# Layer 1 experts on the routed pairs only, through a sorted buffer in DRAM, with the shared expert's products in the attention steps

**Profile.** One profiled execution on the slowest core, in us unless ns is written; L12 is line 12 of the kernel. 1 busy time (PEld: TensorE's weight loads), 2 busy tenths in 40 slices (PEclk: granted clock), 3 DMA queues, 4 the chain that ended last, 5 costly groups with the idle time before them and its releaser, 6 DMA issues.

```text
span 1207.9 us, 23002 instructions
## 1 busy us (share of the span) xinstructions
PE 1117.7 (93%) x8048; PEld 895.4 (74%) x8048; DVE 697.5 (58%) x1847; ACT 434.4 (36%) x969; POOL 357.7 (30%) x487
## 2 busy tenths in 40 slices
PE   5879898998989899898789999999999999999998
PEld 2446566675757567575588888889898998989887
DVE  3835648373665727475447764655656466565644
ACT  1333232533424343433234433333333333333332
POOL 0421331423223231413225532232233232222322
PEclk9769789896989969898889999999999999999999
DMA  9012000000000000000060000000000000000000
GB/s 358 16 73 110 8 1 7 7 5 6 4 7 4 1 5 4 7 5 8 23 220 10 6 14 1 6 13 4 13 4 13 0 4 13 4 13 0 10 5 9
DMA packets 13237, 30.83 MB, mean 26 GB/s; under 512 B 1603, under 2 KB 11075, under 8 KB 11910
## 3 DMA queue, kind: packets, MB, share of 16 engines
q1 hardware_dynamic: 13190, 30.22, 7.2%
HBM read 27.56 MB, written 2.13 MB: 25 GB/s over the span
## 4 chain that ended last, share of the span: by engine, by line
PE 79%; DVE 11%; issue 4%; ACT 3%; POOL 1%; DMA 1%; DVEq 0%; POOLq 0%; SPq 0%; ACTq 0%
PE psum L1289 31%; PE psum L1348 15%; DVE minus_max L1043 7%; PE psum L1515 4%; PE psum L1599 3%; PE psum L1499 3%; PE psum L1520 2%; PE psum L1449 2%; PE psum L1356 2%; PE psum L1276 1%; PE psum L1614 1%; PE psum L1502 1%; PE psum L1570 1%; PE psum L1543 1%; PE psum L1295 1%
## 5 line engine op out<-in xcount | busy, mean ns | idle before, releaser
L539 POOL TENSOR_TENSOR hid_low<-hid,hid_high 128x256 fp32r<-128x256 f32 x264 | 198.8, 753 | 614.2 <-ACT hid_high L657 614.2
L657 ACT ACTIVATE hid_high<-hid 128x256 fp32r<-128x256 f32 x264 | 109.9, 416 | 256.0 <-DVE hid L1150 216.5
L1144 DVE SCALAR_TENSOR_TENSOR hid<-hid,psum 128x256 f32<-128x256 f32 x200 | 83.8, 419 | 180.7 <-ACT hid L774 177.2
L1043 DVE TENSOR_REDUCE minus_max<-psum 128x2 f32<-128x512 f32 (+1 forms) x192 | 119.2, 683 | 28.5 <-PE psum L1454 20.6
L1289 PE MATMUL psum<-hT_ffn_high,moe_high_b 128*128 128x256 f32 x544 | 125.0, 311 | 0.0
L774 ACT ACTIVATE hid<-psum 128x256 f32<-128x256 f32 x200 | 75.9, 380 | 115.5 <-PE psum L1289 101.5
L583 POOL TENSOR_SCALAR_AFFINE_SELECT probs<-probs 128x512 f32<-128x512 f32 x128 | 80.2, 638 | 108.0 <-ACT probs L739 70.8
L739 ACT ACTIVATE probs<-psum 128x1024 f32<-128x1024 f32 x64 | 65.5, 1024 | 125.3 <-PE psum L1515 125.0
L1289 PE MATMUL psum<-hT_ffn_high,moe_low_b 128*128 128x256 f32 x544 | 109.6, 283 | 0.0
L1289 PE MATMUL psum<-hT_ffn_low,moe_high_b 128*128 128x256 f32 x544 | 109.5, 283 | 0.0
L1111 DVE COPY ctx_raw<-psum 128x256 f32<-128x256 f32 x64 | 27.1, 423 | 141.7 <-PE psum L1502 141.7
(11 more groups left out here) (207 smaller groups left out, 2475.2 us busy)
## 6 DMA issues: line engine op xcount, KB each, us to landing
setup_area<-in_wmod SPq DMA_DIRECT2D x2, 1536.0 KB, 11.1
moe_raw_a<-in_moe SPq DMA_DIRECT2D x1, 3072.0 KB, 12.3
moe_raw_b<-in_moe SPq DMA_DIRECT2D x2, 1536.0 KB, 20.0
moe_raw_b<-in_moe SPq DMA_DIRECT2D x2, 1152.0 KB, 19.4
w_raw<-in_w SPq DMA_DIRECT2D x1, 2048.0 KB, 18.7
gate_b_attn<-gate_rows SPq DMA_DIRECT2D x16, 128.0 KB, 2.9
setup_area<-in_wo SPq DMA_DIRECT2D x1, 2048.0 KB, 8.2
gate_b_ffn<-gate_rows SPq DMA_DIRECT2D x16, 128.0 KB, 3.2
```

The lines of the kernel that those rows point to most:

```text
L539: po.tensor_tensor(HL[i][:, :], HB[i][:, :], HH[i][:, :].bitcast(F32), ALU.subtract)\
L657: nc.scalar.activation(HH[i][:, :], HB[i][:, :], ACT.Copy).then_inc(s[high], 1)
L1043: dve.tensor_reduce(to, B_MAX[gg].rearrange("p (r t) -> p r t", r=REP if u == 0 else 2), AX.X, ALU.max, negate=True).then_inc(s["max_done" ...
L1144: dve.scalar_tensor_tensor(hid, hid, 1.0, bank[:, 0:T], ALU.add, ALU.mult)\
```

**Starting point.**

| what | value |
|---|---|
| median of 3 runs | 1210.7 us (1207.53 to 1213.32) |
| the profiled execution | 1209.67 us; its span in the trace 1207.9 us |
| TensorE busy | 1117.7 us (93%), 8048 matmuls |
| VectorE busy | 697.5 us (58%) |
| ScalarE busy | 434.4 us (36%) |
| GpSimd busy | 357.7 us (30%) |
| DMA | 30.83 MB, mean 26 GB/s |
| chain that ended last | TensorE 79%, VectorE 11%, issue 4%, ScalarE 3% |

**Task.**

```python
scores = jax.nn.softmax(x @ gate_w.T, axis=-1)             # 2048 x 16
topk_w, topk_ids = lax.top_k(scores, TOP_K)                # TOP_K = 6
topk_w = topk_w / (topk_w.sum(-1, keepdims=True) + 1e-20)
combine = jnp.einsum('tk,tke->te', topk_w, jax.nn.one_hot(topk_ids, E))
def body(acc, ew):                                         # over the 16 experts
    w13_e, w2_e, c_e = ew                                  # 352 x 256, 256 x 176
    y = _swiglu(x, w13_e, w2_e)                            # silu(g) * u @ w2.T
    return (acc + c_e[:, None] * y, None)
out, _ = lax.scan(body, jnp.zeros_like(x), (w13, w2, combine.T))
out = out + _swiglu(x, sw13, sw2)                          # the shared expert
```

**Patch.** In layer 0, ScalarE's queue fills a DRAM buffer of rows (16 experts x 2048 rows of 1152 bytes) with a padding row, one eighth per sequence. Layer 1 then has two stages.

In the first, the attention part of sequence t runs in eight steps, beside norm, routing and shared expert of sequence t - 1. The shared expert is cut into items of 128 tokens x half of its units, 4 per sequence, 32 in all, each started in every second step. Routing ranks each chosen pair within its expert; GpSimd writes each token's row (its 256 features, its index, its weights) six times into the DRAM buffer with indirect DMAs, 12 per sequence. The shared expert's results go to two DRAM buffers of sums.

In the second, a table gives the expert and first row of each of 112 tiles of 128 rows (12288 pairs / 128 + 16). Each tile is loaded, transposed, split in high and low, multiplied by its expert's gate and up (6 products of 128 x 352), weighted, transposed back in two parts of 88 units, multiplied by the down weights (6 products of 88 x 256), and added into a buffer of sums by an indirect DMA with addition; the two buffers take turns. Then the sums are loaded, gated, added to x, and stored. The loops of layer 1 are written out. The diff, cut to its core, blank lines left out:

```diff
...
+HALVES = 2 * EXP
+SH_AT = HALVES - 4
+WIDE = 2 * INNER
+WCOLS = WIDE + D
+HK = INNER // 2
+REGION = NB * T
+NTOK = NB * T
+PAIRS = NTOK * TOPK
+NT = PAIRS // P + EXP
+NSH = NB * TT * 2
+C_IDX, C_W = D, D + 1
+ROW = 288
+XROWS = EXP * REGION + P
+AROWS = NTOK + P
...
+def g_bank(q):
+    return 5 if q < NSH or q % 2 else 2
+def h_bank(q):
+    return 6 if q < NSH or q % 2 else 3
+def y_bank(q):
+    return 7 if q < NSH or q % 2 else 4
...
+        SLOTS = [(n // 8, n % 8) for n in range(8, 11 + 2 * NSH + 1)]
+        def shared_at(t, k, after):
+            n = 8 * t + k - 11 - after
+            return n // 2 if n >= 0 and n % 2 == 0 and n // 2 < NSH else None
...
+            for t, k in SLOTS:
+                if k == 0 and t < NB:
+                    gate_row(1, 0, t)
+                if k == 1 and t == NB:
+                    sp.wait_ge(L["attn"]["x_done"], 2 * NB)
+                    sp.dma_start(RFL[:, :], routef[:, F_ROW:F_ALL]).then_inc(ld_route, 16)
+                n = shared_at(t, k, 2)
+                if n is not None:
+                    sp.wait_ge(s["y1_done"], n + 1)
+                    at = (n // 2) * P
+                    sp.dma_start(acc[n % 2][at:at + P, :], YB[n % 2]).then_inc(sh_stored[n % 2], 16)
...
+            def load_tile(i):
+                row = sp.value_load(TAB[i:i + 1, 0:1], min_val=0, max_val=EXP * REGION)
+                if i < 4:
+                    for par in range(2):
+                        sp.wait_ge(sent[par], 16 * TT * TOPK * (NB // 2))
+                else:
+                    sp.wait_ge(s["xT_ps"], i - 3)
+                    sp.wait_ge(s["weighted"], i - 3)
+                sp.dma_start(XT[:, i % 4, :], xs[bass.ds(row, P), :]).then_inc(ld_tile[i % 4], 16)
...
+            for par in range(2):
+                sp.wait_ge(added[par], 16 * (NT // 2))
+            for b in range(NB):
+                for h in range(2):
+                    sp.dma_start(ACCR[:, b, h, :].rearrange("p (t d) -> p t d", t=TT),
+                                 acc[h][b * T:(b + 1) * T, :].rearrange("(n p) d -> p n d", p=P)).then_inc(ld_acc[b // 2], 16)
+            for b in range(NB):
+                if b in POOL_TAIL:
+                    sp.wait_ge(s["tail_pool"], POOL_TAIL.index(b) + 1)
+                else:
+                    sp.wait_ge(s["tail_dve"], DVE_TAIL.index(b) + 1)
+                sp.dma_start(out[b * T:(b + 1) * T, :].rearrange("(n p) d -> p n d", p=P), xboth(b)).then_inc(out_stored, 16)
...
+            def send(b, k0, k1):
+                par = b % 2
+                po.wait_ge(s["placed"], b + 1)
+                po.wait_ge(s["row_done"], b + 1)
+                po.wait_ge(s["row_set"], b + 1)
+                if b == 0 and k0 == 0:
+                    po.wait_ge(rows_ready, 16 * (NB + 3))
+                for k in range(k0, k1):
+                    for tt in range(TT):
+                        po.indirect_dma_start(xs[:, :], bass.IndirectOffsetOnAxis(ap=IDX[par][:, tt, k:k + 1], axis=0),
+                                              HR[:, par, tt, :], None).then_inc(sent[par], 16)
+            for t in range(1, NB + 2):
+                if t >= 2:
+                    send(t - 2, 0, 4)
+                if t + 1 < NB:
+                    norm(1, "attn", t + 1)
+                if t >= 2:
+                    send(t - 2, 4, TOPK)
+                if t < NB:
+                    norm(1, "ffn", t)
+            for i in range(NT):
+                q = NSH + i
+                po.wait_ge(s["weighted"], i + 1)
+                po.wait_ge(s["y1_done"], q + 1)
+                if i < 2:
+                    po.wait_ge(sh_stored[i], 16 * NSH // 2)
+                else:
+                    po.wait_ge(added[i % 2], 16 * (i // 2))
+                po.indirect_dma_start(acc[i % 2][:, :], bass.IndirectOffsetOnAxis(ap=IX[:, i:i + 1], axis=0),
+                                      YS[:, i % 4, :], None, compute_op=ALU.add).then_inc(added[i % 2], 16)
...
+            def init_rows(b):
+                n = EXP // NB * REGION
+                dst = xs[b * n:(b + 1) * n, :] if isinstance(b, int) else xs[bass.ds(b * n, n), :]
+                act.dma_start(dst.rearrange("(n p) c -> p n c", p=P),
+                              spread(padrows.rearrange("p (a c) -> p a c", a=1), 1, n // P)).then_inc(rows_ready, 16)
...
+            def tile_tanh(q):
+                act.wait_ge(s["gu_ps"], G0 + q + 1)
+                if q >= 3:
+                    act.wait_ge(s["hidT_ps"], q - 2)
+                nc.scalar.activation(HB[q % 3][:, 0:INNER], BK[g_bank(q)][:, 0:INNER], ACT.Tanh, scale=0.5)\
+                    .then_inc(s["tanh"], 1)
+            def tile_high(q):
+                act.wait_ge(s["hidT_ps"], q + 1)
+                if q >= 3:
+                    act.wait_ge(s["down_used"], G0 + q - 2)
+                nc.scalar.activation(HH[q % 3][0:HK, :], BK[h_bank(q)][0:HK, 0:T], ACT.Copy,
+                                     scale=0.5 if q < NSH else 1.0).then_inc(s["high"], 1)
+            def tile_y(q):
+                act.wait_ge(s["down_used"], G0 + q + 1)
+                if q < NSH:
+                    if q >= 2:
+                        act.wait_ge(sh_stored[q % 2], 16 * (q // 2))
+                    to = YB[q % 2]
+                else:
+                    i = q - NSH
+                    if i >= 4:
+                        act.wait_ge(added[i % 2], 16 * (i // 2 - 1))
+                    to = YS[:, i % 4, :]
+                nc.scalar.activation(to, BK[y_bank(q)][:, 0:D], ACT.Copy).then_inc(s["y1_done"], 1)
...
+            for i in range(-2, NT + 1):
+                if i + 2 < NT:
+                    x_high(i + 2)
+                if 0 <= i + 1 < NT:
+                    tile_tanh(NSH + i + 1)
+                if 0 <= i < NT:
+                    tile_high(NSH + i)
+                if 0 <= i - 1:
+                    tile_y(NSH + i - 1)
+                if i in LAST_AT:
+                    act.wait_ge(ld_last, 32)
+                    late_high_half(2 * 13 + LAST_AT.index(i))
...
+            def gated(q):
+                hid, bank = HB[q % 3][:, 0:INNER], BK[g_bank(q)]
+                dve.wait_ge(s["tanh"], G0 + q + 1)
+                dve.scalar_tensor_tensor(hid, hid, 1.0, bank[:, 0:INNER], ALU.add, ALU.mult).then_inc(s["act1"], 1)
+                dve.wait_ge(s["act1"], q + 1)
+                if q < NSH:
+                    dve.tensor_tensor(hid, hid, bank[:, INNER:WIDE], ALU.mult).then_inc(s["hid"], 1)
+                else:
+                    i = q - NSH
+                    dve.wait_ge(s["weighted"], i + 1)
+                    dve.scalar_tensor_tensor(hid, hid, CC[:, i:i + 1], bank[:, INNER:WIDE], ALU.mult, ALU.mult)\
+                        .then_inc(s["hid"], 1)
+            def tile_low(q):
+                dve.wait_ge(s["high"], G0 + q + 1)
+                hi, ps = HH[q % 3][0:HK, :].bitcast(F32), BK[h_bank(q)][0:HK, 0:T]
+                if q < NSH:
+                    dve.scalar_tensor_tensor(HL[q % 3][0:HK, :], ps, 0.5, hi, ALU.mult, ALU.subtract).then_inc(s["low"], 1)
+                else:
+                    dve.tensor_tensor(HL[q % 3][0:HK, :], ps, hi, ALU.subtract).then_inc(s["low"], 1)
+            def late_low_half(n, done):
+                dve.wait_ge(late_high, done)
+                dve.tensor_tensor(WALL[:, n, 1, :], raw_half(n), WALL[:, n, 0, :].bitcast(F32), ALU.subtract)\
+                    .then_inc(late_low, 1)
...
+            def place(b, st):
+                dve.wait_ge(s["rank_ps"], b + 1)
+                base = spread(RF[:, F_BASE:F_BASE + EXP].rearrange("p (a e) -> p a e", a=1), 1, TT)
+                st(dve, dve.tensor_tensor(PO[:, :, :], RANK.rearrange("p (t e) -> p t e", t=TT), base, ALU.add))
+                st(dve, dve.tensor_tensor(PO[:, :, :], PO[:, :, :], SEL[:, :, :], ALU.mult))
+                for tt in range(TT):
+                    ins = dve.max(MP[:, tt, :], PO[:, tt, :])
                 st(dve, ins)
-                wait(dve, s["cT_ps"], b, 1, 0)
-                st(dve, dve.tensor_copy(CSP[:, :, 0, :], CW[:, :, :]))
-                st(dve, dve.tensor_tensor(CW2[:, :, :], CW[:, :, :], CSP[:, :, 0, :], ALU.subtract))
-                st(dve, dve.tensor_copy(CSP[:, :, 1, :], CW2[:, :, :]))
-                st(dve, dve.tensor_tensor(CW2[:, :, :], CW2[:, :, :], CSP[:, :, 1, :], ALU.subtract))
-                dve.tensor_copy(CSP[:, :, 2, :], CW2[:, :, :]).then_inc(s["csplit"], 1)
+                dve.tensor_scalar(IDX[b % 2][:, :, :], MP[:, :, :], -1.0, None, ALU.add).then_inc(s["placed"], 1)
...
+            for t, k in SLOTS:
+                first, second = (t if t < NB else None), (t - 1 if t <= NB else None)
+                if k == 0 and first is not None:
+                    chain("norm", first)
+                if second is not None:
+                    if k == 0:
+                        chain("norm2", second)
+                    if k == 2:
+                        low_hT(1, second)
```

(191 more changed lines are left out.)

632 lines of the change are left out of this document (327 added, 305 removed).

**After the run.** Run time went up by 1.6%.

The kernel after takes 1228.63 us (median of 4 runs, 1226.01 to 1233.6) against 1209.12 us before; the ratio is 1.0162, with a 95% interval of 1.0115 to 1.0209. It is 1.6% slower. Its profiled execution took 1226.6 us, with a span of 1224.5 us.

What follows compares the result with a forecast made beforehand. TensorE was taken to bound layer 1 before; after, attention about 255 us, tiles 308, turnover 15 and tail 22 made 600 us against about 596, plus 5 to 10 for the fill: 1222 us, range 1140 to 1310.

Steps and rivals of the forecast that it cites:

- The saving on TensorE: Layer 1: 508 us of dense tiles replaced by 322 us of expert tiles and shared items, about 186 us less on TensorE.
- A tile's own pace: Tile stage of layer 1: TensorE's work for one expert tile, about 2.3 us, without waits.
- A turn of the attention stage: Layer 1's attention stage, per sequence: VectorE 26 us busy, 29 to 30 us with waits between engines.
- the lowest price that the estimate names: VectorE's small operations in the attention stage: 0.42 us for 256 columns, against 0.69 us for 512.
- TensorE's clock: Layer 1: no drop was forecast; step times came from the kernel before, where TensorE ran at the full granted clock.
- The tile stage: Layer 1's 112 expert tiles: 2.75 us each with register addresses, waits and two additions in flight, so 308 us.
- a slow case: Tile stage: an addition by DMA taking 7 us makes 3.5 us a tile, kernel about 1300 us; slower overall 0.51.
- The turnover at 15 us: Between attention and tile stages: last scatters, table and first loads add about 15 us.
- the tail at 22 us: After the tiles: waiting for last additions, loading 4 MB of sums and storing, about 22 us.
- 5 to 10 us for filling 38 MB beside layer 0: Layer 0: filling the DRAM buffer beside it may cost another 5 to 10 us.
- 8.6 turns: Layer 1's attention stage: 8.6 turns of 29 to 30 us each, about 255 us.
- The way to a faster kernel: Layer 1: tiles at 2.35 us, turns of 27 us, 532 us, kernel about 1150 us; faster overall 0.42.

**Why the prediction was right, and which of its terms were not.**

The prediction said 1222 us, in a wide range of 1140 to 1310 us, and put 0.51 on slower against 0.42 on faster; the kernel takes 1228.6 us and is 1.6% slower. **The main cause of the outcome: the dense tiles did two jobs, and only one of them was counted as cost.** They kept TensorE busy 99% at the full clock, and the small attention of layer 1 ran in their shadow. With the experts' work taken out, the attention chain stands alone with the shared expert. That stage and the turnover take 282 us, from the last addition of layer 0 to the first tile load, with TensorE busy 61% of it at a mean clock of 0.73; the tiles and the tail come on top with 288 and 27 us, 597.6 us for all of layer 1 where the dense one took 570.0. With all work of the shared expert left out a turn of the attention stage, the time for one sequence, still took 29.2 of its 35.9 us.

Two costs inside these stages are each about as large as the whole loss of 19.5 us. With extra products in TensorE's idle stretches, which nobody waits for and which keep the clock up, layer 1 was 19.0 us shorter and the kernel level with the one before. With four buffers of sums in turn instead of two, layer 1 was 18.7 to 19.7 us shorter, and with both 40.6 us.

- **The saving on TensorE, estimated as 186 us at the full clock: near in size, but not collected.** TensorE's busy time fell by 139 us, a part of its products now running at half rate. In the kernel with the extra products, which take about 58 us by its trace, the rest of the busy time is about 167 us below that of the kernel before. A tile's own pace was put at 2.3 us; with additions out of the way TensorE was busy 99% and a tile took 2.2 to 2.3 us.
- **A turn of the attention stage, put at 29 to 30 us because VectorE would be busy 26 us of it: too short, and for the wrong reason.** A turn took 35.9 us. VectorE was busy about 17 us of it: the small routing operations took 0.15 to 0.25 us each, where the lowest price that the estimate names is 0.42 us. No engine is full; the turn is a chain of dependent steps through TensorE, ScalarE, VectorE and GpSimd, one sequence at a time. Without any of the shared expert's work a turn took 29.2 us, at a clock of 0.62, and with extra products against the lower clock 27.5 us, in which those products still held up some turns.
- **TensorE's clock, which the prediction left out, and from which it took every duration at the full level: this is the step that failed.** In the attention stage the granted clock falls to 0.50 after an idle stretch of 4.60 us. With 56 useless products per turn in the idle stretches the clock was 0.95, a turn 32.4 us and the kernel 1208.5 us, 20 us less and level with the kernel before. That is 3.5 of the 6 us by which the turn was put too short. The Trainium skill, in "TensorE: Matmul & The Clock Gate", section "HAM oscillation — how this bites in real kernels", treats a clock that drops in kernels with gaps between their products; the granted clock of 0.74 here, against 1.00 in the dense stage, agrees.
- **The tile stage, put at 2.75 us a tile and 308 us: 288 us, in the mean 2.58 us a tile with the stalls at its start.** The prediction had the additions by DMA as a slow case, at 7 us each. They take 3.8 us and 0.8 us until the next, which sets 2.3 to 2.4 us a tile with two in flight, just above TensorE's own pace. With four buffers in turn, the last two left out of the final sum, the stage was 19 us shorter. The Trainium skill, in "DMA: Bandwidth & Descriptors", section "Anatomy of one DMA — SWDGE (gpsimd) path", gives about 2.0 us plus the bytes at 436 GB/s for a DMA issued from GpSimd, an estimate of 2.3 us for the 128 KB of a tile. The plain scatters, of 144 KB, took 2.5 us from issue to landing; the additions took 3.8, so that fit is too low for them.
- **The turnover at 15 us and the tail at 22 us:** from the last places to the first tile load 19 us, the tail 26.8 us. The turnover isn't the scatters alone: with 2 instead of 12 a sequence the stretch from the last attention to the first tile load was only 1 us shorter, because the last shared stores ended nearly as late.
- **5 to 10 us for filling 38 MB beside layer 0: nothing.** Layer 0's last attention ended 6 us earlier than before, and from the first to the seventh sequence layer 0 ran at the same pace (383.8 and 383.5 us).

So the total was right by errors that cancel, which is luck. The prediction counts layer 1 from a point 596 us before the end, at 611.9 us of the trace before, where layer 0 still had 26 us to run until its last addition at 637.9. The same work stands 4.7 us earlier in the kernel after (one group of attention products starts at 611.64 and at 606.95 us). From that point the attention stage and turnover took about 302 us where 270 were forecast, the tiles 288 for 308, the tail 27 for 22, and the point itself came about 5 us earlier instead of 5 to 10 us later: 32 and 5 us too little against 20 and 12 us too much. Inside the first of them two more errors met. The turn was 6 us too short, but 8.6 turns were too many: there were about 7.9 turns of 35.9 us up to the last places, for the last sequence, with no attention beside it, took 22 us from its own attention to its places. At 8.6 turns of 35.9 us that stage would have been put at 309 us without the turnover.

The way to a faster kernel that the prediction named needed both turns of 27 us and tiles at TensorE's pace; 27.5 us were seen only with the shared expert gone and the clock kept up.

Ruled out as main causes: the order of the shared products within a step (moved last, 1230.7 us and 36.4 us a turn), and the scatters on GpSimd (2 instead of 12 a sequence, 35.4 us a turn). What stays open is how far a turn would shrink if the attention of two sequences ran beside each other; that wasn't tried. Nor was a kernel with four buffers whose fill leaves layer 0 alone. With extra products and four buffers, layer 1 took 557.0 us against the dense 570.0, but that kernel doesn't load or add the last two buffers, and their fill beside layer 0 cost more than was gained. So no run shows a complete kernel of this form that is faster than the dense one.

**What to carry to other kernels.**

Before taking work away from a full engine, look at what runs in its shadow: here the attention of one sequence took 29.2 us even when alone, ran in the shadow of dense tiles of about 70 us a sequence, and became most of a turn of 35.9 us without them. Price what is left at the clock the engine will be granted with gaps in its work, not at the clock of the full stage. And where DMAs add into one buffer in fixed order, take landing time plus restart, divided by the buffers in turn, as a pace of its own beside that of the engines.

**What the runs showed of the hardware that was not expected.**

- Useless work made the kernel faster. 56 products of 256 columns a turn raised the mean granted clock of the attention stage from 0.74 to 0.95 and cut 20 us of 1229.
- A large DMA of small rows took little time to issue on its own, and held the issuing engine when it stood right behind another large one. The change's fills of 4.6 MB, one per sequence of layer 0 on ScalarE's queue, took 0.6 us each to issue. In a kernel with two more buffers of sums, each filled with 2.2 MB right behind one of these fills, the two added issues took 18.78 and 13.79 us. The first in the timeline of ScalarE's queue:

```profile
108.86 18.78 ACTq L868 DMA_DIRECT2D ffn_sums<-in_padrows  x1
```

ScalarE's next operation waited for it. The waits of the same kernel from 110 to 260 us (engine, line, what ended the wait, us in total, times, longest):

```profile
ACT qk_high L832 <- issue: 19.0, 1, 19.0
...
PE psum L1738 <- DVE qk_low L1235: 13.0, 1, 13.0
```

The wait goes on to TensorE. Layer 0 of that kernel ended 30.2 us later, with 4.4 MB of extra fill, where the change's own 38 MB cost none. With both added fills at the launch, one behind the other, the first took 0.7 us to issue and the second 17.6 us, and layer 0 ended 16.5 us later.
